# Linear attention and a ternary feed-forward block: the prefix's paired products and state sums from float32r parts to scaled float16 parts

## The diff under test

The parts that enter the pairs' products (x_even, x_odd, the weight rows for pairs, T1 to T4) and the state sums (kv_parts) become float16. The weights are scaled by 8192 and k and v by 2048, over the root of the sum of squares of Wk and Wv. That sum is made on VectorE by bn_stats, spread over the partitions by a one-column matmul against ones, and turned into factors on GpSimd; the factors are taken out again in `rest` and where the state is read. The high parts of T1 to T4 are made on ScalarE, no longer on GpSimd, and so are new float16 copies of the weight rows for the pairs (w_pairs); the low ones are made on VectorE. The order of the early work of ScalarE and VectorE changes, and two of the pieces summed ahead of the first pair (sum_piece, 128x1024 each) come later. The first four chunks' and the two plain chunks' projections keep float32r; their k and v then become float16 parts for the state.

```diff
+WEIGHT_FLOOR = 1e-30
+WEIGHT_SCALE = 8192.0
+KV_SCALE = 2048.0
...
-SUMS = {0: [0, 1, 2, 16], 1: [3, 4, 17], 2: [5, 6, 7], 3: [18], 4: [8, 9], 5: [10, 11], 6: [14, 15, 19], 7: [12, 13], 8: [20],
+SUMS = {0: [0, 1], 1: [2, 16, 3, 4], 2: [5, 6, 7], 3: [17], 4: [8, 9], 5: [10, 11, 18], 6: [14, 15, 19], 7: [12, 13], 8: [20],
...
+    w_stats = sb("w_stats", [P, 2 * KT, 6], F32)
+    w_mean = sb("w_mean", [P, 2], F32)
+    w_square = sb("w_square", [P, 1], F32)
+    factors = sb("factors", [P, 7], F32)
...
-    (_, t_raw), (w_t,), (w_q, w_g), (kv,), (hT,) = overlay(
-        [("w_t_high", [P, 4, 2, D], F32), ("t_raw", [P, 4, 2, D], F32)],
-        [("w_t", [P, 2, 4, 2, D], F32R)],
+    (w_t, t_raw), (w_q, w_g), (kv,), (hT,) = overlay(
...
-    (_, even_raw), (x_even,), (y_sum,), (qT,) = overlay(
-        [("x_even_rest", [P, 10, HALF], F32), ("even_raw", [P, 4, HALF], F32)],
-        [("x_even", [P, 2, 7, HALF], F32R)],
+    (x_even, even_raw), (x_plain,), (y_sum,), (qT,) = overlay(
+        [("x_even", [P, 2, 7, HALF], F16), ("even_raw", [P, 4, HALF], F32)],
+        [("x_plain", [P, 2, 4, HALF], F32R)],
...
-        [("kv_parts", [P, KV_SLOTS, 2, 2, D], F32R)])
+        [("w_pairs", [P, 2, 6, D], F16), ("w_pairs_rest", [P, 4, HALF], F32), ("kv_parts", [P, KV_SLOTS, 2, 2, D], F16)])
...
         def project(kind, n, c):
             pe.wait_ge(bank_read, ORDER_ROWS["fv", PLAIN.index((kind, c))])
+            if (kind, c) == PLAIN[0]:
+                pe.wait_ge(total_ready, 1)
             for k in range(KT):
...
-            return lambda b, k: w_kv[:, K_, b, first + k, :]
-
-        def v_rows(first):
-            return lambda b, k: w_kv[:, V_, b, first + k, :]
+            return lambda b, k: w_pairs[:, b, first + k, :]
+        def last_v_rows():
+            return lambda b, k: w_pairs[:, b, 4 + k, :]
...
+            if q == 1:
+                pe.wait_ge(wpairs_lo, 1)
             multiply(q, bank_y(q), A11, k_rows(0))
             if q == 1:
                 pe.wait_ge(bank_read, ORDER_ROWS["pk", FIRST])
+                pe.wait_ge(wpairs_lo, 2)
             else:
                 pe.wait_ge(quarter_added, added(q - 1, K_A))
             multiply(q, bank_x, A12, k_rows(2))
...
-            pe.wait_ge(tlo_ready, 2)
+            pe.wait_ge(tlo_ready, 1)
             multiply(q, bank_y(q), S2, of_t(T2), start=False)
             if q == 1:
                 pe.wait_ge(bank_read, ORDER_ROWS["pk", FIRST + 1])
-                pe.wait_ge(tlo_ready, 3)
+                pe.wait_ge(tlo_ready, 2)
             else:
                 pe.wait_ge(quarter_added, added(q - 1, K_B))
             multiply(q, bank_z, S3, of_t(T3))
...
+            if k == KT - 1:
+                pe.wait_ge(w_squared, 1)
+                pe.wait_ge(bank_read, ORDER_ROWS["fv", 0])
+                pe.matmul(bank(("fv", 0))[:, 0:1], ones[:], w_square[:], start=True, stop=True,
+                          skip_group_check=True).then_inc(squares_spread, 1)
...
+        def high_pairs(n):
+            which, first = ((K_, 0), (K_, 2), (V_, 2))[n]
+            act.wait_ge(factors_ready, 1)
+            act.activation(w_pairs[:, 0, 2 * n:2 * n + 2, :], raw_vk[:, first:first + 2, which, :], ACT.Copy,
+                           scale=factor(OF_WEIGHTS)).then_inc(wpairs_hi, 1)
+        def high_t(n):
+            act.wait_ge(traw_ready, {T1: 1, T3: 2, T2: 3, T4: 4}[n])
+            act.activation(w_t[:, 0, n], t_raw[:, n], ACT.Copy, scale=factor(OF_WEIGHTS)).then_inc(thi_ready, 1)
...
         square_x(-1)
         split_plain()
         for use in SPLIT[:2]:
-            function_of(use)
+            silu_into_slot(use)
         square_x(0)
+        for use in SPLIT[:2]:
+            high_part(use)
         for use in SPLIT[2:2 + FIRST]:
             function_of(use)
         square_x(1)
@@ -1062,13 +1127,19 @@
             function_of(use)
         function_of(PLAIN[0])
         function_of(PLAIN[1])
-        sum_piece(SUMS[0][0])
+        high_pairs(0)
+        high_pairs(1)
         function_of(PLAIN[2])
         square_x(2)
+        high_t(T2)
+        high_t(T3)
         split_x(1)
         function_of(PLAIN[3])
         split_combined(1)
-        for t in SUMS[0][1:]:
+        high_t(T1)
+        high_pairs(2)
+        high_t(T4)
+        for t in SUMS[0]:
...
-            for t in SUMS[q][:1]:
+            for t in SUMS[q][:max(1, len(SUMS[q]) // 2)]:
                 sum_piece(t)
             silu_of(q, V_B)
             high_of(q, V_B)
-            for t in SUMS[q][1:]:
+            for t in SUMS[q][max(1, len(SUMS[q]) // 2):]:
...
-            act.activation(parts_of(use, 0), slot32(use), ACT.Copy).then_inc(hi_ready, 1)
+            act.activation(parts_of(use, 0), slot32(use), ACT.Copy, scale=factor(OF_KV)).then_inc(hi_ready, 1)
...
             dve.wait_ge(hi_ready, e)
+            if in_halves(use):
+                dve.scalar_tensor_tensor(out=parts_of(use, 1), in0=slot32(use), scalar=factor(OF_KV), in1=parts_of(use, 0),
+                                         op0=ALU.mult, op1=ALU.subtract).then_inc(lo_ready, 1)
...
-            dve.wait_ge(traw_ready, 4)
-            dve.wait_ge(thi_ready, n + 1)
-            dve.tensor_tensor(w_t[:, 1, n], t_raw[:, n], w_t[:, 0, n].bitcast(F32), ALU.subtract).then_inc(tlo_ready, 1)
+            dve.wait_ge(thi_ready, T_ORDER.index(n) + 1)
+            dve.scalar_tensor_tensor(out=w_t[:, 1, n], in0=t_raw[:, n], scalar=factor(OF_WEIGHTS), in1=w_t[:, 0, n],
+                                     op0=ALU.mult, op1=ALU.subtract).then_inc(tlo_ready, 1)
+        def low_pairs(n):
+            which, first = ((K_, 0), (K_, 2), (V_, 2))[n]
+            dve.wait_ge(wpairs_hi, n + 1)
+            dve.scalar_tensor_tensor(out=w_pairs[:, 1, 2 * n:2 * n + 2, :], in0=raw_vk[:, first:first + 2, which, :],
+                                     scalar=factor(OF_WEIGHTS), in1=w_pairs[:, 0, 2 * n:2 * n + 2, :],
+                                     op0=ALU.mult, op1=ALU.subtract).then_inc(wpairs_lo, 1)
+        def square_weights():
+            for k in range(KT):
+                for n in (V_, K_):
+                    dve.wait_ge(vk_loaded[k][n], 16)
+                    dve.bn_stats(w_stats[:, 2 * k + n, :], raw_vk[:, k, n, :]).then_inc(w_summed, 1)
+            dve.wait_ge(w_summed, 2 * KT)
+            dve.bn_aggr(w_mean[:], w_stats[:].rearrange("p n s -> p (n s)")).then_inc(w_summed, 1)
+            dve.wait_ge(w_summed, 2 * KT + 1)
+            dve.scalar_tensor_tensor(out=w_square[:], in0=w_mean[:, 0:1], scalar=w_mean[:, 0:1], in1=w_mean[:, 1:2],
+                                     op0=ALU.mult, op1=ALU.add).then_inc(w_squared, 1)
+        def total_of_weights():
+            dve.wait_ge(squares_spread, 1)
+            dve.tensor_scalar(factor(TOTAL), bank(("fv", 0))[:, 0:1], 2.0 * KT * D, WEIGHT_FLOOR, ALU.mult,
+                              ALU.add).then_inc(total_ready, 1)
...
+        square_weights()
         low_plain()
+        total_of_weights()
+        dve.wait_ge(factors_ready, 2)
         for use in SPLIT[:2 * FIRST]:
             low_part(use)
         low_part(PLAIN[0])
         low_part(PLAIN[1])
-        for n in range(2):
-            low_t(n)
+        low_pairs(0)
+        low_pairs(1)
         scale_x(1)
         combine_x(1)
         low_part(PLAIN[2])
+        low_t(T2)
         low_x(1)
-        low_t(2)
+        low_t(T3)
         low_combined(1)
         low_part(PLAIN[3])
-        low_t(3)
+        low_t(T1)
+        low_pairs(2)
+        low_t(T4)
...
-            act.activation(kv[:, 0, t, :], state[t][:], ACT.Copy).then_inc(kvhi_ready, 1)
+            act.activation(kv[:, 0, t, :], state[t][:], ACT.Copy, scale=factor(STATE_BACK)).then_inc(kvhi_ready, 1)
...
-            pool.tensor_tensor(rest[:, cols], rest[:, cols], rms[:, cols], ALU.mult).then_inc(rest_ready, 1)
+            pool.tensor_tensor(rest[:, cols], rest[:, cols], rms[:, cols], ALU.mult).then_inc(rest_made, 1)
+            pool.wait_ge(rest_made, q)
+            pool.tensor_scalar(rest[:, cols], rest[:, cols], factor(WEIGHTS_BACK), None, ALU.mult).then_inc(rest_ready, 1)
+        def make_factors():
+            pool.wait_ge(total_ready, 1)
+            pool.tensor_tensor(factor(ROOT), factor(TOTAL), minus_half[:, 0:1], ALU.pow).then_inc(root_ready, 1)
+            pool.wait_ge(root_ready, 1)
+            pool.tensor_scalar(factor(OF_WEIGHTS), factor(ROOT), WEIGHT_SCALE, None, ALU.mult).then_inc(factors_ready, 1)
+            pool.tensor_scalar(factor(OF_KV), factor(ROOT), KV_SCALE, None, ALU.mult).then_inc(factors_ready, 1)
+        def invert_factors():
+            pool.wait_ge(factors_ready, 2)
+            for made, of in ((WEIGHTS_BACK, OF_WEIGHTS), (KV_BACK, OF_KV)):
+                pool.tensor_tensor(factor(made), factor(of), minus_one[:, 0:1], ALU.pow).then_inc(back_ready, 1)
+            pool.wait_ge(back_ready, 2)
```

(66 more changed lines are left out.)

16 lines of the change are left out of this document (9 added, 7 removed).

## The program it belongs to

```python
def _L0_attn_ref(x, Wq, Wk, Wv, Wg, Wp):           # x: 1 x 4096 x 512
    xn = rms_norm(x)
    q, k, v = (silu(xn @ W.T) for W in (Wq, Wk, Wv))
    g = sigmoid(xn @ Wg.T)
    # causal linear attention, kv = running sum of k_j (outer) v_j
    o = la_kernel(q, k, v, 64) * g
    return o @ Wp.T

def _L0_ffn_ref(x, W_up, W_gate, W_down):          # ternary weights, 2048 experts' rows
    hidden = silu(x @ wu.T) * (x @ wg.T)
    return hidden @ wd.T

x = layernorm(x + _L0_attn_ref(x, ...))
x = layernorm(x + _L0_ffn_ref(x, ...))
```

## Where the time went without the edit

| what | before |
|---|---|
| time, median of 3 runs | 394.57 us |
| the profiled execution's own time | 394.34 us |
| its span on the slowest core | 392.4 us |
| granted TensorE clock, share of full speed, all cores | 0.994 to 0.997 |
| busy share: TensorE, VectorE, ScalarE, GpSimd | 98%, 74%, 60%, 19% |
| matmuls state<-kv_parts, 128x512 | x336 |
| matmuls work<-w_t, 128x512, from x_odd and x_even | x144 and x120 |
| matmuls work<-w_kv, 128x512, from x_even and x_odd | x138 and x108 |
| mean of the kv_parts low part on VectorE | 812 ns |
| VectorE busy from 100 to 140 us | 35.16 us of 40 |
| ScalarE busy from 100 to 140 us | 31.21 us of 40 |

### Its profile

One profiled execution on the slowest core, in us unless ns is written; L12 is line 12 of the kernel. 1 busy time (PEld: TensorE's weight loads), 2 busy tenths in 40 slices (PEclk: granted clock), 3 DMA queues, 4 the chain that ended last, 5 costly groups with the idle time before them and its releaser, 6 DMA issues.

```text
span 392.4 us, 5639 instructions; the slowest of 8 cores (390.9 to 392.4 us)
## 1 busy us (share of the span) xinstructions
PE 382.9 (98%) x2070; PEld 311.6 (79%) x2070; DVE 292.1 (74%) x422; ACT 236.1 (60%) x414; POOL 74.4 (19%) x97
## 2 busy tenths in 40 slices
PE   8999999999999999999999999999999999999993
PEld 7888878888888888888888888889887887788652
DVE  3557994769889786889877688998788766665465
ACT  4579588787777688667668627353411665555300
POOL 1078921303414303124002100000002200000001
PEclk9999999999999999999999999999999999999998
DMA  7889632701655425043080631323000000000002
GB/s 193 287 257 322 228 89 78 253 11 54 219 176 195 162 90 179 2 133 129 7 259 9 251 126 55 107 74 142 0 2 1 2 3 0 2 0 2 2 27 80
DMA packets 12411, 41.25 MB, mean 105 GB/s; under 512 B 1376, under 2 KB 1632, under 8 KB 12256
## 3 DMA queue, kind: packets, MB, share of 16 engines
q1 hardware_dynamic: 12240, 40.83, 31.5%
q10 hardware_dynamic: 144, 0.07, 0.1%
HBM read 39.85 MB, written 1.05 MB: 104 GB/s over the span
## 4 chain that ended last, share of the span: by engine, by line
PE 78%; DVE 11%; issue 3%; ACT 3%; DMA 2%; POOL 1%; POOLq 0%; SPq 0%; ACTq 0%; DVEq 0%
PE work L535 35%; PE state L535 20%; PE work L830 6%; PE state L830 4%; PE state L869 3%; PE work L555 3%; PE state L555 3%; PE work L869 2%; PE state L780 1%; DMA stage_c<-w_ffn 1%; DVE code_sum L1360 1%; DMA raw_vk<-w_vk 1%; DVE code_sum L1363 1%; DVE below L1343 1%; DVE codes L1345 1%
## 5 line engine op out<-in xcount | busy, mean ns | idle before, releaser
L535 PE MATMUL state<-kv_parts 128*128 128x512 f32 x336 | 83.6, 393 | 0.0
L535 PEld LDWEIGHTS state<-kv_parts 128*128 128x128 f32 x336 | 62.3, 188 | 12.8
L1262 DVE TENSOR_TENSOR kv_parts<-t,kv_parts 128x512 fp32r<-128x512 f32 x56 | 45.1, 812 | 22.1 <-ACT kv_parts L990 18.0
L983 ACT ACTIVATE t<-t,rest 128x512 f32<-128x512 f32 x33 | 23.8, 722 | 21.7 <-DVE t L1321 21.7
L535 PE MATMUL work<-w_t,x_odd 128*128 128x512 f32 x144 | 35.6, 389 | 0.0
L535 PE MATMUL work<-w_kv,x_even 128*128 128x512 f32 x138 | 33.5, 390 | 0.0
L535 PEld LDWEIGHTS work<-w_t,x_odd 128*128 128x128 f32 x144 | 27.0, 188 | 5.6
L535 PEld LDWEIGHTS work<-w_kv,x_even 128*128 128x128 f32 x138 | 25.8, 188 | 5.3
L535 PE MATMUL work<-w_t,x_even 128*128 128x512 f32 x120 | 29.6, 389 | 0.0
L990 ACT ACTIVATE kv_parts<-t 128x512 fp32r<-128x512 f32 x44 | 27.8, 632 | 1.1
L535 PE MATMUL work<-w_kv,x_odd 128*128 128x512 f32 x108 | 26.6, 390 | 0.0
(11 more groups left out here) (203 smaller groups left out, 798.7 us busy)
## 6 DMA issues: line engine op xcount, KB each, us to landing
rows<-x_rows SPq DMA_DIRECT2D x14, 512.0 KB, 6.6
x_raw<-x_pairs SPq DMA_DIRECT2D x12, 512.0 KB, 7.4
stage_r<-w_ffn SPq DMA_DIRECT2D x10, 512.0 KB, 7.0
stage_e<-w_ffn SPq DMA_DIRECT2D x8, 512.0 KB, 5.5
stage_s<-w_ffn SPq DMA_DIRECT2D x8, 512.0 KB, 5.9
stage_c<-w_ffn SPq DMA_DIRECT2D x8, 512.0 KB, 3.7
late<-w_late SPq DMA_DIRECT2D x6, 512.0 KB, 4.9
raw_vk<-w_vk SPq DMA_DIRECT2D x8, 256.0 KB, 8.0
```

Of the source, the lines that this page charges most:

```text
L535: mm = pe.matmul(dst, lhs(a), rhs(b), start=start and n == 0, stop=stop and n == 2, skip_group_check=True)
L983: act.activation(slot32(use), src, ACT.Silu, scale=rest[:, use[1]:use[1] + 1]).then_inc(quarter_silu, 1)
L1262: dve.tensor_tensor(parts_of(use, 1), slot32(use)[:, 0:cols], parts_of(use, 0).bitcast(F32), ALU.subtract).then_inc(lo_ready, 1)
```

## Measured

New time over old: 1.0074, so slower.

The changed kernel took 397.4 us (median of 7 runs) and the kernel before, run beside it, 395.03 us. The ratio is 1.0074, with a 95% interval of 1.0056 to 1.0092: 0.7% slower, where 389.0 us was forecast.

A forecast was written before the change was run, and what follows sets the result against it. TensorE, busy in 98% of the span, was taken to bound the kernel where the change acts. 394.6 - 8.4 (matmuls) + 2.5 (start) + 0.3 (waits) gave 389.0 us, between 387.0 and 391.8.

The forecast's parts named there:

- The gain of the matmuls: State and eleven pairs: 798 matmuls (336 and 462) that change type save about 10.5 ns each, 8.4 us, all on the path.
- The steady pairs: A pair shrinks from about 15.2 to 14.5 us; VectorE would be 92 to 93% busy, 0.3 us allowed for waits.
- ScalarE has room: Steady pairs: ScalarE was taken to have spare time; no loss of its own was counted for it there.
- The rival that the prediction named: VectorE can't follow the shorter pair and the longer start costs TensorE some 7 us more: about 396 us; slower by over 0.2%: 0.06.
- The start: Added work ahead of the first pair and its first snapshot, x parts and snapshot each about 1 us late: 2.5 us in all.
- ScalarE's last read of an early K bank: Ahead of the first pair: it would begin near 33 us, not 31.61, with TensorE wanting the banks at 33.48: about 0.3 us lost.

## Afterwards

### Why the prediction was wrong

The main cause: the matmuls got faster by what was forecast, but in the pairs TensorE was paced by the dependent row of works of ScalarE and VectorE, which the change made longer. With those two engines' side work cut (sums and codes shortened, two low parts of weights moved) the eleven pairs took 158.1 us against 166.96 in the kernel before; in the changed kernel as it is they took 167.99. So 8.9 us were gained and 9.9 us were lost again to waits.

- **The gain of the matmuls, forecast as 8.4 us for 798 matmuls: right in size.** Twelve now take 2.59 us where they took 2.72. A pair, 66 of them and two small ones, falls from 15.19 to 14.36 us where nothing waits. That is 0.83 us, 0.1 us more than 66 x 10.9 ns; the two small matmuls that spread the norms, with what follows them, took 0.1 us less too (the last pair, which has none, falls by 0.72 us). But all of the 8.9 us comes from the 726 matmuls in the pairs; the 72 around them, 0.8 us of the forecast, gave nothing that shows. The saving had been priced from a row whose operands are fp8e4 codes and float16 hT, not float16 twice; that float16 with float16 goes at the same rate was assumed, and came true.
- **The steady pairs, forecast with 0.3 us of waits because VectorE would be 92 to 93% busy and "ScalarE has room": this step failed.** Pairs 3 to 11 lost 5.2 us (134.4 us where 129.1 are possible). A busy share doesn't answer the question: VectorE was as busy as before (117.1 us between 66 and 212 us on one core, 117.6 before), ScalarE for 115.7 of these 146 us, 109.7 before. What counts is a row of some ten works on both engines, each waiting for the one before, from one pair's snapshot to the next product of TensorE. In the kernel before, the last of them ended 0.09 us before TensorE's weight load needed it in pairs 2, 3 and 7, and 0.29 to 1.02 us before in the others, which no view of waits shows. The change took 0.8 us from TensorE's side of the pair and added to the row: a high part took 719 ns with the factor as operand and 632 without, the low part 0.75 us and not 0.69. Leaving the factor out for k and v alone gave back 3.65 us; putting such an operand into the kernel before, with its matmuls untouched, cost 1.8 us, and of its pairs just the four with the smallest reserve grew. The Trainium skill says, in "ScalarE: Activation LUTs", section "What ACT_TABLE_LOAD costs", that each per-partition pointer operand adds about 93 ns to an activation; the trace agrees (87 ns), and this was to be had before the run.
- **Which engine: both, in different pairs.** With ScalarE's sums of weights shortened, pairs 2 and 3 lost their waits and pairs 6 and 7 more than half of theirs; with VectorE's codes shortened, pairs 4, 5, 9 and 11 did. The rival that the prediction named, VectorE unable to follow and a longer start, at about 396 us, came near the measured 397.4, but took only one of the two engines for it.
- **The start, forecast as 2.5 us: too small, and for the wrong reason.** The first pair began 1.2 us later, forecast as 1, and the 0.5 us that the state sums ahead of it save did not show, because TensorE then waited 0.4 to 1.1 us for the low part of x_odd, which VectorE makes. The 0.3 us forecast for ScalarE's last read of an early K bank showed on one core of eight. For what comes next I followed ScalarE alone. VectorE had seven low parts of weights to make, and two of them stood ahead of the first sum of a quarter: pair 1 had 2.3 us of wait. Moving those two behind the scaling of x brought it from 17.03 to 14.65 us once ScalarE's first sums were short as well. Pair 2 lost 2.15 us, which went when the first six sums were shortened. In all the start cost about 6 us (1.2 + 0.5 + 2.4 + 2.15), more than twice the forecast.
- **The clock, not forecast.** On three of eight cores the granted clock fell to 1.2 GHz behind the wait in pair 1, and the pair took 1.7 us more; pair 2 then took 0.3 to 0.9 us less, so about 1 us was left, on just the three cores that end last.
- **The way out of the pairs, not forecast.** From the last pair to the first matmul with w_q it took 29.0 us, 28.1 before: TensorE waited 0.7 us for the low part of x_own on VectorE, which had come late through the pairs. With VectorE's codes shortened the wait was 0.3 us and the way 28.4 us.

Together, as medians over the cores: -8.9 in the pairs' matmuls, +9.9 of waits in them, +1.2 ahead, +0.9 behind, +3.1 us; the median core's span grew by 3.4, the slowest core's by 2.8 and the time by 0.7%.

What isn't settled: how the 1.2 us by which the first pair starts later divide. The plain projections already start 0.8 us later (28.1 against 27.3 us); 0.3 us of that goes with the new one-column matmul, and the rest stands in the first 12 matmuls, which wait for weights and whose end differs by about 1 us between the cores of one run anyway. The wait of 0.4 to 1.1 us for x_odd comes at least in part of the operand: the kernel before, with the operand alone, had one of 0.7 us and began its first pair 0.8 us later. What the new order of low parts and the factors' way over GpSimd add wasn't run by itself.

### What to carry to other kernels

An engine that is 98% busy and shows no waits tells nothing about how near the others are to stopping it. Before making its work shorter, measure the reserve at each of its semaphores: the end of the work that releases it against the start of the instruction that needs it. Do it for each repetition of a stretch: it was 0.09 us in three of eleven pairs here and 0.29 to 1.02 us in the others. Where it is smaller than what faster matmuls would save, expect waits there until the row of works behind them gets shorter. Price a new operand or form in that row, not by the engine's busy share, and place work that nobody needs yet (here two low parts of weights) behind the work that others wait for: the order alone was worth 3.9 us here, once ScalarE's first sums were short, 2.4 us of it as wait and the rest as a clock that no longer fell.

### What the runs showed of the hardware

- A 128x512 copy on ScalarE takes 632 ns, and 719 to 722 ns with a per-partition scale operand (measured factors or a column of ones, float16 or float32r output).
- Matmuls of 512 columns follow each other at 215.8 ns with float16 operands and at 226.7 ns with float32r; the weight load takes 98 ns and 188 ns.
- Behind the same wait of 2.3 us ahead of the same matmul the granted clock fell to 1.2 GHz on some cores and not on others: three of eight in the changed kernel, three of the four compared with the first six sums shortened. Where that wait was gone (pair 1 in 14.65 us) it fell on none of the four.
